# Relation products for pairs of groups, the filter's bias on VectorE, and other waits for the message pass's fetches

## What was changed

The five places of the ring form the units (0, 1), (2, 3) and (4). The scaled sums of a unit's two groups stand side by side, 60 columns each, the second from column 64, so that a product has 124 columns for a pair and 60 for the lone group. Relation products, the copy of the node rows and the placing are made once for each unit; the placing of a pair fills two windows, and VectorE adds each of them, as before one by one. `shift` carries the pair's second half, raised by 64. In the message pass the filter's bias leaves TensorE: VectorE adds it in a pass of its own into `filt_sb` and then multiplies from there. The attributes are fetched three groups ahead as soon as their slot's transpose is done, the window and `dst` one group ahead as soon as their slot's product and one-hot are done, and only the slots still wait for the scatter. The core of the diff:

```diff
...
 TRIPLE = (0, 1, 0, 1, 2)
+
+UNITS = ((0, 1), (2, 3), (4,))
 RING = SLOTS * C * 2 * HALF
+UNIT_OF = tuple(u for u, slots in enumerate(UNITS) for _ in slots)
+SUMS = len(UNITS) * (R // 2) * P
 SIDE = C * BK + (SLOTS * C * BK + 1) // 2 + 3 * BK
...
     return (i + (s + by) // SLOTS, (s + by) % SLOTS)
+
+
+def unit_rows(u):
+    return (len(UNITS[u]) - 1) * W + U
 
...
         hot = ring[:, 0:RING].rearrange("p (b c k) -> p b c k", b=SLOTS, c=C)
-        sums_sb = loc_or_attr[:, 0:SLOTS * C * HALF].rearrange("p (b r c n) -> p b r c n", b=SLOTS, r=R // 2, c=C)
+        sums_sb = loc_or_attr[:, 0:SUMS].rearrange("p (b r k) -> p b r k", b=len(UNITS), r=R // 2)
         onehot_s = ring[:, 0:SITER * C * P].rearrange("p (s c n) -> p s c n", s=SITER, c=C)
...
 
-                    def nodes(i, s):
-                        n = i * SLOTS + s
-                        pe.wait_ge(sums_ready, n + 1)
-                        at_least(pe, nodes_ready, n)
+                    def nodes(i, u):
+                        m, rows_n = i * len(UNITS) + u, unit_rows(u)
+                        pe.wait_ge(sums_ready, i * SLOTS + UNITS[u][-1] + 1)
+                        at_least(pe, nodes_ready, m)
                         for r in range(R // 2):
-                            ins = nc.tensor.matmul(ps[0:U, NODES * BANK:NODES * BANK + D],
-                                                   sums_sb[:, s, r].rearrange("p c n -> p (c n)"),
+                            ins = nc.tensor.matmul(ps[0:rows_n, NODES * BANK:NODES * BANK + D],
+                                                   sums_sb[:, u, r, 0:rows_n],
                                                    wpair[:, layer, r, :], start=(r == 0), stop=(r == R // 2 - 1))
                         ins.then_inc(nodes_made, 1)
 
-                    def gather_window(i, s):
-                        n = i * SLOTS + s
-                        pe.wait_ge(nodes_ready, n + 1)
-                        pe.wait_ge(spread_ready, n + 1)
-                        pe.wait_ge(window_added, n + 1)
+                    def gather_window(i, u):
+                        m, rows_n, w = i * len(UNITS) + u, unit_rows(u), len(UNITS[u]) * W
+                        pe.wait_ge(nodes_ready, m + 1)
+                        pe.wait_ge(spread_ready, m + 1)
+                        pe.wait_ge(window_added, i * SLOTS + UNITS[u][0] + 1)
                         nc.tensor.sem_inc(pe_go, 1)
-                        nc.tensor.matmul(ps[0:D, WINDOW * BANK:WINDOW * BANK + W], nodes_sb[:, s, :],
-                                         spread[:, s, :], start=True, stop=True).then_inc(window_made, 1)
+                        nc.tensor.matmul(ps[0:D, WINDOW * BANK:WINDOW * BANK + w], nodes_sb[0:rows_n, u, :],
+                                         spread[0:rows_n, u, 0:w], start=True, stop=True).then_inc(window_made, 1)
 
...
                             if not (first and s < 2):
-                                nodes(*step(i, s, -2))
+                                j, t = step(i, s, -2)
+                                if t == UNITS[UNIT_OF[t]][-1]:
+                                    nodes(j, UNIT_OF[t])
                             if not (first and s < 4):
-                                gather_window(*step(i, s, -4))
+                                j, t = step(i, s, -4)
+                                if t == UNITS[UNIT_OF[t]][-1]:
+                                    gather_window(j, UNIT_OF[t])
                             if count or rank:
                                 buckets(i, s, last and s == SLOTS - 1)
 
                     if count:
                         nc.tensor.matmul(bank(COUNTS, BK), ones[0:1, :], filled[0:1, :], start=True, stop=False)
                     rounds_of_five(body)(pe)
-                    for s in range(SLOTS - 2, SLOTS):
-                        nodes(ITERS - 1, s)
-                    for s in range(SLOTS - 4, SLOTS):
-                        gather_window(ITERS - 1, s)
+                    for u in range(1, len(UNITS)):
+                        nodes(ITERS - 1, u)
+                    for u in range(len(UNITS)):
+                        gather_window(ITERS - 1, u)
 
...
                         dve.wait_ge(norms_in[s], i * 32 + 32)
-                        at_least(dve, nodes_made, n - SLOTS + 1)
-                        nc.vector.tensor_tensor(sums_sb[:, s], ps[:, at:at + C * HALF].rearrange(
+                        u = UNIT_OF[s]
+                        at_least(dve, nodes_made, (i - 1) * len(UNITS) + u + 1)
+                        to = sums_sb[:, u, :, (s - UNITS[u][0]) * W:(s - UNITS[u][0]) * W + U]
+                        nc.vector.tensor_tensor(to.rearrange("p r (c n) -> p r c n", n=CW), ps[:, at:at + C * HALF].rearrange(
                             "p (c r n) -> p r c n", c=C, n=CW), norm_in[:, s].rearrange(
                                 "p (c r n) -> p r c n", c=C, n=CW), ALU.mult).then_inc(sums_ready, 1)
 
-                    def make_spread(i, s):
-                        n = i * SLOTS + s
-                        at_least(dve, window_made, n - SLOTS + 1)
-                        nc.vector.tensor_scalar(spread[:, s, :], iota[0:U, 0:W], shift[:, bass.ds(n, 1)], None,
+                    def make_spread(i, u):
+                        m, rows_n, w = i * len(UNITS) + u, unit_rows(u), len(UNITS[u]) * W
+                        at_least(dve, window_made, m - len(UNITS) + 1)
+                        nc.vector.tensor_scalar(spread[0:rows_n, u, 0:w], iota[0:rows_n, 0:w],
+                                                shift[0:rows_n, bass.ds(i * SLOTS + UNITS[u][0], 1)], None,
                                                 ALU.is_equal).then_inc(spread_ready, 1)
 
                     def add_window(i, s):
                         n = i * SLOTS + s
                         cells = agg[:, bass.ds(window(dve, i, s), W)]
-                        dve.wait_ge(window_made, n + 1)
+                        u = UNIT_OF[s]
+                        at = WINDOW * BANK + (s - UNITS[u][0]) * W
+                        dve.wait_ge(window_made, i * len(UNITS) + u + 1)
                         dve.wait_ge(window_added, n + 1)
-                        nc.vector.tensor_tensor(cells, cells, ps[0:D, WINDOW * BANK:WINDOW * BANK + W], ALU.add
-                                                ).then_inc(window_added, 1)
+                        nc.vector.tensor_tensor(cells, cells, ps[0:D, at:at + W], ALU.add).then_inc(window_added, 1)
 
...
                                 take_ranks(*step(i, s, -1))
-                            if not first:
-                                add_window(*step(i, s, -5))
+                            if not first and s == UNITS[UNIT_OF[s]][-1]:
+                                for t in UNITS[UNIT_OF[s]]:
+                                    add_window(i - 1, t)
                             if not (last and s + 1 >= SLOTS) and (count or rank):
                                 make_buckets(*step(i, s, 1))
                             norm_sums(i, s)
-                            make_spread(i, s)
+                            if s == UNITS[UNIT_OF[s]][-1]:
+                                make_spread(i, UNIT_OF[s])
                             if not (first and s < 1) and rank:
...
 
+                    def fetch_attr(i, s):
+                        n = i * SLOTS + s
+                        at_least(sp, attr_turned, n - SLOTS + 1)
+                        nc.sync.sem_inc(sp_go, 1)
+                        sp.dma_start(attr[:, s, :].rearrange("p (c d) -> p c d", c=C),
+                                     av[bass.ds(n, 1)].rearrange("o p c d -> p (o c) d")).then_inc(attr_ready[s], 16)
+
+                    def fetch_window(i, s):
+                        n = i * SLOTS + s
+                        row = window(sp, i, s)
+                        at_least(sp, wrows_made, n - SLOTS + 1)
+                        nc.sync.sem_inc(sp_go, 1)
+                        at_least(sp, near_ready, n - SLOTS + 1)
+                        nc.sync.sem_inc(sp_go, 1)
+                        for h in range(2):
+                            sp.dma_start(window_in[h * W:(h + 1) * W, s, h * D:(h + 1) * D],
+                                         wxh[bass.ds(row, W), :]).then_inc(window_ready[s], 16)
+                        for h in range(2):
+                            cs = slice(h, C, 2)
+                            m = len(range(h, C, 2))
+                            sp.dma_start(pair_in[h * W:(h + 1) * W, s, 0:m * P].rearrange(
+                                "w (m p) -> w m p", m=m), dv[bass.ds(n, 1), cs, :].to_broadcast([W, m, P])
+                                         ).then_inc(pair_ready[s], 16)
+
+                    def fetch_slots(i, s, first):
+                        if not first:
+                            sp.wait_ge(scattered[s], i * (16 * C))
+                        if not windowed:
```

(104 more changed lines are left out.)

## The computation

```
h = relu(ln(x))
for l in range(3):                      # the relational passes
    m   = einsum('nd,rdh->rnh', h, W[l])[edge_type, src]
    m  *= 1 / max(count of (dst, edge_type), 1)
    h   = segment_sum(m, dst) + h @ Wroot[l] + b[l]      # relu between layers
x = x + h
h = relu(ln(x))
Wxh = h @ Wl.T + bl                     # the message pass
f   = silu(edge_attr @ Wf1.T + bf1) @ Wf2.T + bf2
y   = h + segment_sum(f * Wxh[dst], src)
out = x + (ln(y, eps) * gamma + beta)
```

## The kernel as it stood

| what | value |
|---|---|
| median of three runs | 22,580.91 us |
| the profiled execution: its time, its span | 22,598.19 us, 22,596.4 us |
| busy: TensorE matmul, weight load, VectorE, ScalarE, GpSimd | 12,638.9, 9,783.0, 8,155.3, 1,552.4, 13,072.5 us |
| gathers of the layer passes, line 705 | 9,375, 1,067 ns each, idle before them 4,922.2 us in all |
| the same, most of those from 7,000 to 7,034 us | 0.94 us each, 0.30 us idle between two |
| scatters of the message pass, line 981 | 3,125, 970 ns each, idle before them 2,245.1 us in all |
| weight load of the relation products, line 730, 60 columns | 178 ns |
| weight load of the filter's second product, line 1027, 128 columns | 292 ns |
| mean granted clock of TensorE over the span | 0.67 |

### Its profile

How to read it: one execution, slowest core, us unless ns; L and a number is a source line. 1 busy time by engine, 2 the same in 40 slices (tenths; PEclk the granted TensorE clock), 3 DMA queues, 4 the chain that set the end, 5 groups by cost and what they waited for, 6 DMA issues and landing times. The chain is left out here.

```text
span 22596.4 us, 350788 instructions
## 1 busy us (share of the span) xinstructions
PE 12638.9 (56%) x104679; PEld 9783.0 (43%) x104679; DVE 8155.3 (36%) x16136; ACT 1552.4 (7%) x5062; POOL 13072.5 (58%) x12542
## 2 busy tenths in 40 slices
PE   3334544444455555555556676766755555544588
PEld 1233433433344444444435555555543334333377
DVE  5622222222233333333345555555521111111169
ACT  0000000000000000000000000000011111111100
POOL 0056666666666666666556666666645556655510
PEclk5556666666666666666667777777666666666689
DMA  1022222222222222222232222222222222222244
GB/s 36 0 68 52 53 53 52 53 53 53 50 52 52 52 52 52 52 52 52 49 98 52 52 53 52 52 53 52 51 59 65 65 65 66 66 64 65 66 114 124
DMA packets 2018880, 1311.42 MB, mean 58 GB/s; under 512 B 1256962, under 2 KB 1814995, under 8 KB 2016181
## 3 DMA queue, kind: packets, MB, share of 16 engines
q1 hardware_dynamic: 1615121, 879.74, 15.0%
q0 software_dynamic: 403680, 430.74, 9.8%
HBM read 1138.25 MB, written 173.95 MB: 58 GB/s over the span
## 5 line engine op out<-in xcount | busy, mean ns | idle before, releaser
L705 POOL DMA_INDIRECT rows<-h_table,idx_ring x9375 | 10000.5, 1067 | 4922.2 <-issue 2940.1
L721 PE MATMUL ps<-xn,rows 128*64 128x96 f32 x37500 | 3744.8, 308 | 3608.4 <-issue 2988.0
L721 PEld LDWEIGHTS ps<-xn,rows 128*64 128x64 f32 x37500 | 2626.5, 174 | 4415.0 <-issue 4200.8
L730 PE MATMUL ps<-wpair,loc_or_attr 128*60 128x64 f32 x30000 | 3194.5, 269 | 2309.6 <-issue 1765.0
L981 POOL DMA_INDIRECT bucketed<-xn,slot_ring x3125 | 3030.8, 970 | 2245.1 <-DVE xn L1108 1278.0
L730 PEld LDWEIGHTS ps<-wpair,loc_or_attr 128*60 128x60 f32 x30000 | 2822.0, 178 | 2710.6 <-issue 2529.5
L840 DVE TENSOR_TENSOR loc_or_attr<-ps,norm 128x480 f32<-128x480 f32 x1875 | 1230.2, 656 | 4563.0 <-remote 4181.4
L828 DVE TENSOR_TENSOR xn<-iota,key 128x960 f32<-128x960 f32 x1875 | 2151.9, 1148 | 10.0 <-PEq L284 9.5
L1108 DVE TENSOR_TENSOR xn<-ps,rows 128x320 f32<-128x320 f32 x625 | 307.5, 492 | 4348.5 <-remote 1791.8
L855 DVE TENSOR_TENSOR wide<-wide,ps 64x64 f32 x1875 | 407.6, 217 | 3332.6 <-remote 2966.6
L996 PE MATMUL ps<-ident,loc_or_attr 128*128 128x128 f32 x1875 | 474.8, 382 | 1919.2 <-DMA loc_or_attr<-in_edge_attr_dram 1843.6
(11 more groups left out here) (207 smaller groups left out, 10198.0 us busy)
## 6 DMA issues: line engine op xcount, KB each, us to landing
norm<-norms_table SPq DMA_DIRECT2D x3750, 120.0 KB
rows<-h_table,idx_ring POOLq DMA_INDIRECT x9375
loc_or_attr<-bucketed SPq DMA_DIRECT2D x726, 162.5 KB, 2.2
loc_or_attr<-in_edge_attr_dram SPq DMA_DIRECT2D x625, 160.0 KB
xn<-in_dst_dram SPq DMA_DIRECT2D x625, 96.0 KB
bucketed<-xn,slot_ring POOLq DMA_INDIRECT x3125
xn<-in_dst_dram SPq DMA_DIRECT2D x625, 64.0 KB
idx_ring<-idx SPq DMA_DIRECT2D x1875, 2.5 KB
```

Of the source, the lines that this page charges most:

```text
L705: nc.gpsimd.indirect_dma_start(out=rows[:, s, c, :], out_offset=None, in_=htab, in_offset=bass.IndirectOffsetOnAxis(ap=idx_ring[:, s, c:c ...
L721: ins = nc.tensor.matmul(ps[h * D:(h + 1) * D, at:at + HALF], rows[:, s, c, :], hot[:, s, c, h * HALF:(h + 1) * HALF], start=True, stop=True)
L730: ins = nc.tensor.matmul(ps[0:U, NODES * BANK:NODES * BANK + D], sums_sb[:, s, r].rearrange("p c n -> p (c n)"), wpair[:, layer, r, :], st ...
```

## Measured

The kernel now needs 1.0% more time.

The kernel became slower: 22,808.51 us (median of six runs, 22,767.17 to 22,844.92) against 22,569.51 us of the kernel before beside it, a ratio of 1.0104 with a 95% interval from 1.0091 to 1.0117. The profiled execution took 22,742.57 us, less than any of the six, so its stages show 144 us of a difference that is 239 us in the medians.

What follows compares the result with a forecast made beforehand. It took TensorE's late buffer releases to hold GpSimd's gathers in the layer passes, and waits for attributes and messages to hold the message pass: 22,581 - 600 - 800 = about 21,180 us, range 20,350 to 22,300 us.

Steps and rivals of the forecast that it cites:

- each fetch waits for the scatter of the group five before: Message pass: the reason given for TensorE's 1,759.3 us of waiting for the edge attributes.
- 800 us of the message pass: Message pass: attributes fetched three groups ahead let scatters run nearly back to back; about 1,030 us to gain, 800 us taken.
- the attributes would be there in time: Message pass: fetching three groups ahead was to end TensorE's 1,759.3 us of waiting for the edge attributes.
- instruction supply after the loop's branch: Layer passes: the reading of TensorE's slow stretch, once in about 40 us, with products 1.1 us apart; expected to stay.
- 600 us forecast for the layer passes: Three layer passes: gain expected back of some 1,960 us (13% of 15,000 us) that GpSimd's gathers stood behind TensorE.
- GpSimd would wait less for TensorE: Layer passes: GpSimd's gathers stood 654 us in 5,000 us behind TensorE's buffer releases; fewer TensorE records were to shorten this.
- TensorE's saving of 2 us a loop: Layer passes: 32 weight loads at 292 and 16 at 178 ns against 80 at 178 ns.
- VectorE's room: Message pass: VectorE was said to have room for the bias's added pass of about 0.5 us a group.

## Afterwards

### Why the prediction was wrong

**The main cause.** The change was forecast to save 1,400 us and cost 239 us, because the message pass goes at the pace of the sync engine's own instructions, and the new fetches gave that engine more of them. In 5,000 us of the message pass the sync engine, which issues all of the fetches, waited 1.0 us for scatters before the change and 4.8 us for anything after it: nothing holds it back but its own stream, and the pass can't go faster than that. With the new fetches alone the kernel took 22,792.05 us against 22,575.12 us, and its message pass grew by 220 us of the 288 us that it grew by in the whole change.

**The step that failed: "each fetch waits for the scatter of the group five before".** From this the forecast drew that fetching earlier would give 800 us of the message pass back. The program does wait there, but the wait had long been over. In the trace of before, the fetch of the attributes was issued a median of 6.5 us after that scatter had landed, and within 1 us of it in only 2% of the groups. TensorE's 1,759.3 us of waiting for the attributes were real, and their cause was the sync engine's lateness. So taking away the scatter's wait freed nothing, and the two waits that replaced it, with the steps around them, came on top: 20.6 instructions a group became 24.8. With four semaphore increments more on the sync engine, which nobody waits for, the message pass of the kernel after grew by 0.20 us a group in the one run made, 0.05 us for each. At that price the 4.2 instructions that the new order added are an estimated 0.21 of the 0.36 us a group that it cost alone; the rest isn't told apart.

**The wait moved.** The forecast was right that the attributes would be there in time: that wait fell to 0.4 us. But `dst` comes through the same engine, and VectorE makes the one-hot of the next group ahead of the message of this one. Its wait for `dst` is 3,568.9 us now, and GpSimd waits 1,099.3 us for messages, no less than before. Where 800 us were to be gained, the pass lost 288.

**The slow stretches were read wrongly.** In both kinds of pass there are stretches in which instructions take many times their usual length with nothing to wait for. The forecast laid those of TensorE to instruction supply after the loop's branch and expected them to stay. They did stay, but in the message pass they come with GpSimd: after four scatters back to back a third of the sync engine's instructions last over 600 ns, after eight a half. A pause of 2.34 us behind each group's scatters, which leaves the loops of the other engines as they were, took the sync engine's slow instructions from 2.37 a group to 0.04. The Trainium skill says in "Runtime: NRT & Kernel Launch", section "Instruction fetch mechanics", that a branch to a target outside the fetched pages costs a stall for the fetch. By that rule the stretches would not have gone with a pause of another engine. The trace shows no such stall in the loops: the page of the profile after counts 34 and 43 packets on the two instruction queues q8 and q14 in the whole span, against 123 rounds of the loop in each pass, and none from 11,400 to 16,200 us, which is nearly all of the third layer pass. That TensorE's stretches in the layer passes come from GpSimd too was not tested by itself.

GpSimd's some 8 to 9 us a group in the message pass, where its five scatters alone take 6.35 us, fit a reading that the runs don't prove: it runs ahead, the others slow down, it runs out of work and pauses, they catch up. With a pause put in by hand, 1.17 us behind each group in both kinds of pass, the kernel before took 0.984 of its time.

**The layer passes: right in direction by luck.** Of the 600 us forecast for the layer passes came 119, the third pass got longer, and the way forecast, that GpSimd would wait less for TensorE, didn't happen: between its gathers GpSimd stood idle 325 us more, and the gathers themselves were busy 444 us less, 1,019 ns each instead of 1,067. No step of the forecast had that, and why they got shorter is open.

The term that failed is TensorE's saving of 2 us a loop. At the upper level of the clock a set of sixteen records took 1.06 us with 60 columns and 1.95 us with 124, at the lower level 1.91 and 3.57 us. So the sets of one loop went from 5.3 to 5.0 us, or from 9.6 to 9.1 us: 0.3 to 0.5 us saved. The forecast had added up the lengths of single weight loads, but these overlap: sixteen loads of 133 ns, the median at the upper level, would be 2.1 us, twice what the set takes. The Trainium skill says in "TensorE: Matmul & The Clock Gate", section "LDWEIGHTS (loading the stationary operand)", that a load's time goes with its columns; the trace agrees in direction, with 188 against 133 ns for a load at the upper level, and with 1.84 times the time of a set for 2.07 times the columns.

The saving hardly shows in the busy time of these products (3,133.9 against 3,194.5 us), since more of them ran at the lower level of the clock, which was not in the sum. The mean granted clock is 0.61 over the span against 0.67, and 0.57 against 0.72 in the third pass, and 73% of the relation products' weight loads ran at the lower level, against 54% before. Why the clock fell isn't known from these runs.

**VectorE's room.** The bias's added pass on VectorE was said to have room. Alone it cost 0.18% (0.09 to 0.28%) and 41 us of the message pass. VectorE stands waiting for most of that pass, but the bias pass of 0.48 us lies between the arrival of `dst` and the message.

**What stays open.** The parts, 217 us for the fetches, 47 for the bias and 119 us back in the layer passes, make 145 us. That it is nearly the 144 us by which the profiled executions differ is in part chance, as the first two are differences of medians and the third one of traces. The medians of the whole change differ by 239 us: the profiled execution before lay 29 us above its median and the one after 66 us below, and in which stage these 95 us lie isn't known. Why a run of GpSimd's transfers holds up the other engines' instructions isn't known from these runs either.

### What to carry to other kernels

A wait in the program is not a wait in the trace: before an early fetch is priced, look when the awaited event came and when the fetch was issued. If it was issued microseconds later and its engine waited for nothing in between, that engine is the limit, and fewer instructions on it are worth more than fewer dependencies. And where one engine issues indirect transfers without a gap, see whether the other engines' register instructions take longer the further such a run has come; then that engine's idle time may not be there to be won, and a short pause behind each group of transfers is worth a try: here it took the kernel before to 0.984 of its time.

### What the runs showed of the hardware that was not expected

- While GpSimd issues indirect transfers back to back, the sync engine crawls: after eight transfers of a run half of its register and semaphore instructions last over 600 ns, mostly about 0.7 us, where some tens of ns are usual. In the message pass five transfers and 2.34 us of pause keep it away (0.04 slow instructions a group against 2.37); five and 1.17 us do not (2.09).
- In the second layer pass of the kernel before, TensorE's weight loads fall from 11.7 per us in the first 2.5 us of a run of gathers to 1.6 per us after 10 us. How much of that is TensorE waiting wasn't told apart.
- A fill of 200 numbers a partition on GpSimd took 0.28 us and one of 1,600 1.45 us, but GpSimd's next transfer began 0.89 us after either.
- In the kernel with the fill of 1,600, VectorE's one-hot took 1,179 ns on average, against 436 ns after the change without a fill.
- The gathers of the layer passes became shorter without a change to them, 1,067 to 1,019 ns, while GpSimd's idle time before them grew by 319 us (325 us without the waits between passes). Why is open.
